# Reordered opening of a cross-attention and expert kernel: zero matmuls, batch 0 first, per-bank waits

**Profiler page.** The page is one execution under the profiler, slowest core; times in us unless marked ns, Lnnn a source line. Parts: engine busy times, 40 slices in busy tenths (PEclk is TensorE's granted clock), DMA queues, the critical chain, the costliest instruction groups (busy, mean ns, idle before and its releaser), DMA issues.

```text
span 152.2 us, 2865 instructions
## 1 busy us (share of the span) xinstructions
PE 129.6 (85%) x1024; PEld 100.6 (66%) x1024; DVE 105.3 (69%) x349; ACT 70.5 (46%) x171; POOL 46.0 (30%) x60
## 2 busy tenths in 40 slices
PE   0397888989999999770696999999999989599992
PEld 0262455546555666450595999898788979499981
DVE  0346986999678884378959969692646599986033
ACT  3032367657666885410618135800073799470110
POOL 8364000000000000023600038746900079887300
PEclk9999999999999999965559999999999999999998
DMA  5899989600000000099600000000000000010042
GB/s 130 250 405 444 439 377 413 214 2 4 0 0 6 0 6 0 0 379 448 278 4 0 0 0 6 1 2 5 0 4 2 0 24 19 4 43 26 24 142 80
DMA packets 6405, 15.92 MB, mean 105 GB/s; under 512 B 1440, under 2 KB 4736, under 8 KB 5872
## 3 DMA queue, kind: packets, MB, share of 16 engines
q1 hardware_dynamic: 5168, 14.80, 25.7%
q0 software_dynamic: 640, 0.51, 1.3%
q10 hardware_dynamic: 576, 0.36, 0.8%
HBM read 14.37 MB, written 1.38 MB: 103 GB/s over the span
## 4 chain that ended last, share of the span: by engine, by line
PE 69%; DVE 20%; DMA 3%; issue 3%; POOL 2%; ACT 1%; SPq 0%; DVEq 0%
PE A L996 12%; PE C L816 9%; PE D L1052 8%; PE D L803 6%; PE C L984 6%; DVE arena L1187 5%; PE A L793 4%; DVE arena L1560 4%; DMA arena<-ctxT 3%; PE A L1031 3%; PE A L1102 3%; PE A L965 2%; PE C L768 2%; PE D L1041 2%; PE C L770 2%
## 5 line engine op out<-in xcount | busy, mean ns | idle before, releaser
L630 ACT ACTIVATE arena<-C 128x512 f32<-128x512 f32 x32 | 18.9, 594 | 11.7 <-PE C L816 11.3
L1187 DVE CUSTOM_DVE_ANT_0 arena<-A,arena 128x512 f32<-128x512 f32 x32 | 20.2, 686 | 4.8 <-PE A L793 4.6
L561 POOL DMA_INDIRECT y_table<-arena,slot x12 | 16.9, 1409 | 14.6 <-DVE arena L1580 11.6
L816 PE MATMUL C<-cst,arena 128*128 128x128 f32 x128 | 20.5, 284 | 0.5 <-ACT arena L630 0.2
L996 PE MATMUL A<-arena,kw 128*128 128x161 f32 x128 | 18.8, 301 | 1.3 <-DVE arena L1509 1.3
L816 PEld LDWEIGHTS C<-cst,arena 128*128 128x128 f32 x128 | 13.6, 141 | 9.4 <-issue 6.9
L996 PEld LDWEIGHTS A<-arena,kw 128*128 128x128 f32 x128 | 17.7, 189 | 2.1 <-DVE arena L1509 1.6
L1052 PE MATMUL D<-arena 128*128 128x161 f32 x128 | 18.6, 301 | 0.4 <-DVE arena L1560 0.4
L1052 PEld LDWEIGHTS D<-arena 128*128 128x128 f32 x128 | 17.7, 189 | 0.9 <-issue 0.7
L529 POOL TENSOR_TENSOR rstd<-var,mhalf 128x4 f32<-128x4 f32 x1 | 1.0, 1030 | 53.9 <-DVE var L1350 53.9
L551 POOL DMA_INDIRECT slot_table<-pair,dest x8 | 9.1, 1139 | 17.0 <-DVE pair L1465 14.9
(11 more groups left out here) (210 smaller groups left out, 208.9 us busy)
## 6 DMA issues: line engine op xcount, KB each, us to landing
kw<-KW SPq DMA_DIRECT2D x1, 4096.0 KB, 16.1
arena<-KW SPq DMA_DIRECT2D x1, 4096.0 KB, 12.8
mw<-MW SPq DMA_DIRECT2D x2, 1024.0 KB, 19.0
arena<-ctxT SPq DMA_DIRECT2D x4, 256.0 KB, 6.4
arena<-mask SPq DMA_DIRECT2D x1, 768.0 KB, 7.7
y_table<-zeros SPq DMA_DIRECT2D x1, 512.0 KB, 20.8
arena<-y_table SPq DMA_DIRECT2D x2, 256.0 KB, 2.9
xs<-x SPq DMA_DIRECT2D x1, 256.0 KB, 3.7
```

Of the source, the lines that this page charges most:

```text
L561: pool.indirect_dma_start(out=y_table, out_offset=bass.IndirectOffsetOnAxis(ap=slot[0:m, j, n, 0:1], axis=0), in_=yn[0:m, n, j], in_offset ...
L630: act.activation(PT[:, m % 4], C[m % 2][:, :], ACT.Exp).then_inc(probsT_kept, 1)
L816: last = nc.tensor.transpose(C[m % 2][:, j * P:(j + 1) * P], S[:, b % SBUFS, 4 * g + j, t * P:(t + 1) * P], ident)
L1187: last = v.tensor_tensor_reduce(S[:, b % SBUFS, h], BANK[j], mbias[:, b], 1.0, -NEG, ALU.add, ALU.max, mx0[:, b, h:h + 1])
```

**Timings so far.**

- median of 3 runs: 154.67 us (153.39 to 155.06)
- the profiled execution's own time: 154.13 us
- its span (first to last instruction): 152.2 us
- busy: PE, DVE, ACT, POOL: 129.6, 105.3, 70.5, 46.0 us
- mean granted TensorE clock: 0.952 of full speed

**Reference program.**

```python
q = split_heads(layernorm(x) @ Wq + bq)          # x: (4, 128, 128)
k = split_heads(ctx @ Wk + bk)                   # ctx: (4, 2048, 128)
v = split_heads(ctx @ Wv + bv)
scores = einsum('bhtd,bhTd->bhtT', q, k) / sqrt(16)
scores = where(mask, scores, -1e30)
summed = einsum('bhtT,bhTd->bhtd', softmax(scores), v)
x = x + where(wipe, 0, merge_heads(summed)) @ Wo + bo
x = x + attn_over_batches(layernorm(x))
x = x + experts(layernorm(x))                    # 8 experts, top 2
```

**Modification.**

- PE first runs ten matmuls on zeros (bf16, 128x512) into a bank that nothing has used yet. They wait only for the memset of `zeros`, which POOL now does first.
- x arrives in two transfers, batch 0 alone first, then batches 1 to 3; DVE takes batch 0's statistics before it waits for the rest, and POOL makes `rstd` in two steps. The context of batch 0 is therefore SP's third transfer, and `cst` moves to ACT's queue as its second.
- PE: keys of batch 0, transpose of batch 0's x, values of batch 0, queries of batch 0, the other three transposes, `scores(0, 0)`, and only then the queries of batches 1 to 3, keys and values of batch 1, `scores(0, 1)`.
- `QM` of batches 1 to 3 is made by ACT instead of DVE, between the values of batch 0 and the keys of batch 1.
- Keys and values of batches 0, 1 and 3 use bank pair C, those of batch 2 pair D; each matmul waits for the copy out of its own bank (`kv_kept` by one) instead of for both.
- ACT shifts two heads of `scores(0, 0)` before it keeps keys and values of batches 2 and 3.

```diff
...
         C = [ctx.enter_context(nc.psum_tensor(f"C{i}", [P, 512], F32)) for i in range(2)]
...
         OV = D
-        KV = [C, D]
+        KV = [C, C, D, C]
         X = [C[0], C[1]]
...
         HID = [[a[:, 0:512], a[:, 512:1024]] for a in A]
...
         YN = X
-        x_in = sem("x_in")
+        x_first_in = sem("x_first_in")
+        x_rest_in = sem("x_rest_in")
         ident_in = sem("ident_in")
...
         wqkv_in = sem("wqkv_in")
...
         @block.sync
         def _(sp):
-            sp.dma_start(xs[:], x).then_inc(x_in, 16)
+            sp.dma_start(xs[:, 0], x[:, 0]).then_inc(x_first_in, 16)
+            sp.dma_start(xs[:, 1:B], x[:, 1:B]).then_inc(x_rest_in, 16)
             sp.dma_start(ctx_t[:, 0], ctxT[0, :, HEAD * P:]).then_inc(ctx_in[0], 16)
-            sp.dma_start(cst[:, 0:C_FIRST], consts[:, 0:C_FIRST]).then_inc(ident_in, 16)
             sp.dma_start(mask_u8[:, :, HEAD * P:], mask[:, :, HEAD * P:]).then_inc(mask_in, 16)
...
                 sp.dma_start(ctx_t[:, b], ctxT[b, :, HEAD * P:]).then_inc(ctx_in[b], 16)
...
         @block.gpsimd
         def _(pool):
+            nc.gpsimd.memset(zeros[:], 0.0).then_inc(ones_made, 1)
             nc.gpsimd.memset(ones[:], 1.0).then_inc(ones_made, 1)
...
             nc.gpsimd.memset(row_w[:], 0.0).then_inc(row_w_cleared, 1)
-            nc.gpsimd.memset(zeros[:], 0.0).then_inc(ones_made, 1)
             nc.gpsimd.memset(ones16[:], 1.0).then_inc(ones_made, 1)
...
             pool.wait_ge(own_part_made, 1)
...
                 nc.gpsimd.memset(v[:, :, HD + 1:], 0.0).then_inc(pads_made, 1)
                 nc.gpsimd.memset(v[:, :, HD:HD + 1], 1.0).then_inc(pads_made, 1)
-            pool.wait_ge(ones_made, 2)
-            pool.wait_ge(var_ready, B)
-            nc.gpsimd.tensor_scalar(vare[:], mv[:, :, 1], EPS, None, ALU.add).then_inc(eps_added, 1)
-            pool.wait_ge(eps_added, 1)
-            nc.gpsimd.tensor_tensor(rstd[:], vare[:], mhalf[:], ALU.pow).then_inc(rstd_made, 1)
+            pool.wait_ge(ones_made, 3)
+            for k, (lo, hi) in enumerate(((0, 1), (1, B))):
+                pool.wait_ge(var_ready, hi)
+                nc.gpsimd.tensor_scalar(vare[:, lo:hi], mv[:, lo:hi, 1], EPS, None, ALU.add).then_inc(eps_added, 1)
+                pool.wait_ge(eps_added, k + 1)
+                nc.gpsimd.tensor_tensor(rstd[:, lo:hi], vare[:, lo:hi], mhalf[:, lo:hi], ALU.pow).then_inc(rstd_made, 1)
             pool.wait_ge(row_w_cleared, 1)
             nc.gpsimd.memset(row_w[:].rearrange("p a b -> p (a b)")[:, 0::E2 + 1], 1.0 / F2).then_inc(row_w_made, 1)
...
         @block.scalar
...
             act.dma_start(wqkv[:], Wqkv).then_inc(wqkv_in, 16)
+            act.dma_start(cst[:, 0:C_FIRST], consts[:, 0:C_FIRST]).then_inc(ident_in, 16)
             act.dma_start(vec[:], vecs).then_inc(vec_in, 16)
...
             act.dma_start(bo_row[:], bo.partition_broadcast(P)).then_inc(wo_in, 16)
...
             def keep_keys(b):
                 act.wait_ge(kv_made, 2 * b + 1)
-                act.activation(kT[:, b], KV[b % 2][0][:, :], ACT.Identity, bias=vec[:, BK:BK + 1], scale=1.0
+                act.activation(kT[:, b], KV[b][0][:, :], ACT.Identity, bias=vec[:, BK:BK + 1], scale=1.0
                                ).then_inc(kv_kept, 1)
...
                 act.wait_ge(kv_made, 2 * b + 2)
-                act.activation(V[:, b, :, :, 0:HD], KV[b % 2][1][:, :].rearrange("p (t h w) -> p t h w", t=TAIL, h=H),
+                act.activation(V[:, b, :, :, 0:HD], KV[b][1][:, :].rearrange("p (t h w) -> p t h w", t=TAIL, h=H),
                                ACT.Copy).then_inc(kv_kept, 1)
...
                 keep_values(b)
-            keep_keys_values(0)
+            keep_keys(0)
             act.wait_ge(bq_made, 1)
...
                                ).then_inc(qm_first, 1)
+            keep_values(0)
+            act.wait_ge(qT_made, 1)
+            for p in range(2):
+                act.activation(QM[:, p, 1:B], D[0][:, P:B * P].rearrange("p (b q) -> p b q", b=B - 1), ACT.Identity,
+                               bias=bq2[:, p:p + 1], scale=parity[:, p:p + 1]).then_inc(qm_last, 1)
             keep_keys_values(1)
-            keep_keys_values(2)
-            keep_keys_values(3)
             def shift(n, heads=(0, 1)):
                 b, u = divmod(n, 2)
...
                         shift(n + 1, (t,))
             shift(0)
+            keep_keys_values(2)
+            keep_keys_values(3)
             for n in range(6):
                 exponentials(n)
...
         def _(pe):
...
             pe.sem_inc(h_kv, CREDIT)
-            def keys_values(b):
+            def keys(b):
                 pe.wait_ge(ctx_in[b], 16)
-                if b >= 2:
-                    pe.wait_ge(kv_kept, 2 * (b - 1))
-                k, v = KV[b % 2]
-                mm(k[:, :], wk[:], ctx_t[:, b], start=True, stop=True).then_inc(kv_made, 1)
+                mm(KV[b][0][:, :], wk[:], ctx_t[:, b], start=True, stop=True).then_inc(kv_made, 1)
+
+            def values(b):
                 for t in range(TAIL):
-                    last = mm(v[:, t * P:(t + 1) * P], ctx_t[:, b, t * P:(t + 1) * P], wv[:], start=True, stop=True)
+                    last = mm(KV[b][1][:, t * P:(t + 1) * P], ctx_t[:, b, t * P:(t + 1) * P], wv[:], start=True, stop=True)
                 last.then_inc(kv_made, 1)
-            pe.wait_ge(wqkv_in, 16)
-            keys_values(0)
-
-            pe.wait_ge(ident_in, 16)
-            for b in range(B):
+            def features(b):
                 pe.wait_ge(xn_made, b + 1)
                 nc.tensor.transpose(D[0][:, b * P:(b + 1) * P] if b else BANK[0][:, 0:P], xn[:, b], ident).then_inc(xnT_made, 1)
-                if b == 1:
-                    pe.wait_ge(xnT_kept, 1)
-                    mm(D[1][:, 0:P], wq[:], xnT[:, 0:P], start=True, stop=True).then_inc(qT_first, 1)
-            pe.wait_ge(xnT_kept, 2)
-            mm(D[0][:, P:B * P], wq[:], xnT[:, P:B * P], start=True, stop=True).then_inc(qT_made, 1)
+
+            pe.wait_ge(ones_made, 1)
+            for _ in range(10):
+                mm(BANK[3], zeros16[:, 0:P], zeros16[:, :], start=True, stop=True)
+            pe.wait_ge(wqkv_in, 16)
+            keys(0)
+            pe.wait_ge(ident_in, 16)
+            features(0)
+            values(0)
+            pe.wait_ge(xnT_kept, 1)
+            mm(D[1][:, 0:P], wq[:], xnT[:, 0:P], start=True, stop=True).then_inc(qT_first, 1)
+            for b in range(1, B):
+                features(b)
             def scores(b, u):
...
                     pe.wait_ge(qm_first, u + 1)
+                elif u == 0:
+                    pe.wait_ge(qm_last, 2)
                 pe.wait_ge(kv_kept, 2 * b + 1)
...
                     last = mm(BANK[j], QM[32 * j:32 * j + 32, u, b], kT[32 * j:32 * j + 32, b], start=True, stop=True)
...
                 last.then_inc(o_tok, 1)
             scores(0, 0)
+            pe.wait_ge(xnT_kept, 2)
+            mm(D[0][:, P:B * P], wq[:], xnT[:, P:B * P], start=True, stop=True).then_inc(qT_made, 1)
+            pe.wait_ge(kv_kept, 1)
+            keys(1)
+            pe.wait_ge(kv_kept, 2)
+            values(1)
+            scores(0, 1)
+            pe.wait_ge(qm_first, 2)
             pe.wait_ge(qm_last, 2)
-            pe.wait_ge(qm_first, 2)
-            keys_values(1)
-            scores(0, 1)
-            keys_values(2)
-            keys_values(3)
+            keys(2)
+            values(2)
+            pe.wait_ge(kv_kept, 3)
+            keys(3)
+            pe.wait_ge(kv_kept, 4)
+            values(3)
+            scores(1, 0)
             pe.wait_ge(pads_made, 4)
...
             pe.wait_ge(kv_kept, 2 * B)
-            scores(1, 0)
             tiles(0)
...
             tiles(1)
...
                 dve.wait_ge(dv, count[0])
             own(v.memset(nmxh[:], NEG))
-            dve.wait_ge(x_in, 16)
-            for b in range(B):
+            dve.wait_ge(x_first_in, 16)
+            own(v.bn_stats(stats[:, 0], xs[:, 0]))
+            own_done()
+            v.bn_aggr(mv[:, 0], stats[:, 0]).then_inc(var_ready, 1)
+            dve.wait_ge(x_rest_in, 16)
+            for b in range(1, B):
                 own(v.bn_stats(stats[:, b], xs[:, b]))
-            for b in range(B):
+            for b in range(1, B):
                 dve.wait_ge(dv, count[0] - (B - 1) + b)
...
             def normed(blocks):
-                dve.wait_ge(rstd_made, 1)
+                dve.wait_ge(rstd_made, 2 if blocks[0] else 1)
                 for b in blocks:
                     v.tensor_scalar(xn[:, b], xs[:, b], mv[:, b, 0:1], rstd[:, b:b + 1], ALU.subtract, ALU.mult).then_inc(xn_made, 1)
...
                 dve.wait_ge(xnT_made, hi)
                 v.tensor_copy(xnT[:, lo * P:hi * P], (D[0] if lo else BANK[0])[:, lo * P:hi * P]).then_inc(xnT_kept, 1)
-            dve.wait_ge(var_ready, B)
-            normed((0, 1))
-            keep_xnT(0, 0, 1)
-            normed((2, 3))
+            dve.wait_ge(var_ready, 1)
```

(9 more changed lines are left out.)

**Estimate beforehand.** PE was taken to bound the kernel (69% of a 152.2 us span), the change touching its first 25 us. The opening gains 3.5 and a removed wait 0.9: 154.13 - 4.4 = 149.7, range 148.6 to 152.5.

**After the run.** New time over old: 0.968, so faster.

The changed kernel takes 148.88 us in the median of 4 runs (148.26 to 149.39); the kernel before 154.57 (153.39 to 155.06, 4 runs). The ratio is 0.968, with a 95% interval of 0.963 to 0.974. The profiled execution took 149.39, its span is 147.6.

What follows compares the result with a forecast made beforehand.

Steps and rivals of the forecast that it cites:

- To the first scores: Opening up to `scores(0, 0)`: it starts at 9.9 instead of 13.34, 3.4 earlier, behind the last transposes.
- The clock: PE at the start of batch 0's keys: clock up at 6.46 after the zero matmuls, keys 2.04 to 1.13.
- first rival: Opening: clock not up when the context lands; 2.0 lost, less 0.45 slack, so 1.5; gain 2.9, 151.2; chance 0.18.
- rival 1: Opening: clock not up when the context lands, keys near 2.04; gain 2.9, time 151.2; chance 0.18.
- `keep_scores` beside POOL's `xb`: DVE after the first scores: 11.1 to 13.6, no stretch from POOL; at worst +0.8.
- QM on ACT: Before the keys of batch 1 are kept: ACT gains two instructions, 1.2 for both, with 1.7 of slack behind.
- its 3.5 at the second scores and 0.9 at the third: `scores(0, 1)` 3.5 earlier; `scores(1, 0)` another 0.9 from no longer waiting for all keys; 4.4 together.
- The split of x: Opening transfers: x in two parts costs nothing, covered by the wait for the context.
- Nothing fixed in time behind the opening: Behind the third scores: large weights landed by 31.3, so nothing catches a gain of a few us.
- Rival 2: Opening: context lands 1.6 later or POOL stretches `keep_scores` by up to 0.8; gain 2.8, 151.3; chance 0.10.
- Rival 3: Before batch 0's keys: zero matmuls outlast the wait for data, ending at 13.5, 7.0 late; 156.7; chance 0.04.
- Rival 4: Later part eats the opening's gain, for instance clock returning 3 us later; up to 3 us, 152.7; chance 0.10.

Runs made afterwards that it cites:

- x whole: Changed kernel with x in one transfer again (statistics stay split), so the context of batch 0 is SP's second transfer; ratio 0.972 to the kernel before.

**Why the prediction was right.**

The forecast was 149.7 with a gain of 4.4, the likeliest of its cases; measured 148.88, a gain of 4.7 in the profiled executions (154.13 to 149.39) and 5.7 between the medians. By its steps:

- **To the first scores, 9.9 forecast, 10.08 found; second 13.8 and 13.88; third 18.6 and 18.64.** That three steps agree so well is partly luck: two terms of the first were off and cancelled. The context was put at 6.46 and landed at 7.01; the three normalizations were put at 1.4 beside POOL and took 0.85, because the mask was late as well. The path was another, too: the forecast had the first scores wait for the last transpose (9.9) and ACT's masked queries ready at 9.45, but they waited for ACT (10.04), and the transposes were done by 9.83. With the 0.55 us of the late context added, the forecast's own path over ACT gives 10.0, so that part was well priced. In other profiles with this order of transfers the context landed between 5.5 and 7.3, so 6.46 is in the middle of what it does. A small slip: keys were counted with 0.99 us and no time from landing to start; it took 0.13, and 1.10.
- **The clock** was up when the keys began (1.10), as forecast; the no-zeros run shows what it is worth, 2.0 us, where the first rival's sum had 1.5. A zero matmul costs 0.43 at the lower clock, forecast 0.5. The Trainium skill, "TensorE: Matmul & The Clock Gate", section "What's actually happening", says that the moment of the rise is not tied to the kernel's start; the runs agree. In this profile all ten were slow; in two others ten took 3.82 and 3.70, so it rose inside the burst; with twenty they stand 0.43 apart until 6.19; and keys that began at 5.4 and 5.6 were still partly slow. So in these runs the clock rose at a moment between about 4 and over 6 us of the span. (The forecast calls the clock that isn't up "the second rival"; in its list it is rival 1.)
- **`keep_scores` beside POOL's `xb`** was put at no cost. From 11.29 to 13.88 it released PE in 2.6, before in 2.6 (14.70 to 17.29): right.
- **QM on ACT** was put at 1.2 and cost 1.23; put back on DVE, it lengthens the opening by 2.1 us, and bank pairs with their waits by 2.4, each without the 0.4 that POOL added in that profile. Both are prices inside the new order and can't be added up to the gain, of which only 1.1 lies between first and third scores. The forecast had no separate price for either; it had them inside its 3.5 at the second scores and 0.9 at the third.
- **The split of x** was costed at nothing, and x whole shows no loss and no gain.
- **Nothing fixed in time behind the opening**: in both kernels and ten of the experiments, from the third scores to the end of the span it is 128.6 to 129.5 us, over third scores from 17.7 to 23.0. Only the masked queries on DVE (130.2) and the third scores moved ahead, where that distance means something else, lie outside. The gain passes through whole.

Rival 2, context late or DVE slowed by POOL, is real in part. The context's landing differs by 1.8 us between profiles with the same order of transfers, and POOL beside the normalizations cost 0.4 us at the first scores there, and 0.9 with x whole. That is not the form that I priced: POOL slows the normalizations and not `keep_scores`, whose instructions took 0.69 as before. Rival 3's mechanism was made to happen with twenty zeros. Rival 4 didn't come: the distance behind the third scores stayed. The 1.0 us by which the gain in the medians exceeds that in the profiles was not explained; the interval holds a gain of 4.0 to 5.8 us. In the second measurement, on another chip, the medians are 153.54 and 148.90, a gain of 4.6, so the 5.7 is more likely scatter of the first.

**What to carry to other kernels.**

In a kernel that opens with a load, give TensorE matmuls on zeros while it waits, as many as end before the data lands: here they brought 1.2 to 1.3%, and twenty, which outlasted the transfer, cost about 1.6 us of it again. Then look for waits that cover more than the hazard (a pair of banks for one bank, a late operand in front of early work): putting one of each kind back cost 2.4 us of the opening. Judge an opening by distances between its own steps, since the landing of the first transfers moves by more than 1 us between runs.

**What the runs showed of the hardware.**

- GpSimd and VectorE in each other's way: three `tensor_scalar` of 128x128 f32 in SBUF take 0.85 us alone and up to 2.14 beside a GpSimd `tensor_scalar` from bytes to f32, which itself takes 2.71 to 2.88 for four. With x whole one VectorE instruction gets through per GpSimd instruction, and the first scores stand 0.9 us further behind the keys. Whether a mask that lands sooner makes a whole kernel slower was not measured.
- The same 256 KB transfer, issued at 1.64 and third in its queue in seven profiles, took from 3.9 to 5.6 us to land.
- Matmuls on zeros do release the clock: keys at 7.14 take 1.10 us behind them, and 2.05 at 6.29 without. The column of the granted clock reads 1.00 also where durations are those of the lower level (2.00 to 6.00 and 6.10 to 8.00), so in the opening the clock is better read from the length of a known matmul.
